# A vision tower with experts: edge products from high and low parts, and a new order of the side steps

### What is the reference?

```
gray  = 0.2989 R + 0.587 G + 0.114 B                       # 256 x 256 per image
edge  = (|gray * sx| + |gray * sx.T|) / 2                  # two 3 x 3 Scharr filters, zero padding
h     = concat(cls_tok, edge)                              # 257 rows of 256
h     = h + windowed_attention(layernorm(h)) @ W_out       # 16 heads of 16, window 128
y     = layernorm(h)
x     = y + causal_attention(rope, rmsnorm(y) * ln1) @ wo  # 16 query heads, 4 key and value heads
x     = x + sum of the 2 best of 8 experts (silu(h w1) * (h w3)) w2, h = rmsnorm(x) * ln2
out   = h + x
```

### Which lines change?

The grey image is split in a high part (`gray_h`, a copy by ScalarE into float32r) and a low part (`gray_l`, a subtraction on VectorE), the band matrices likewise, once at the start. A filter's product is now high x high + low x high + high x low: nine float32r matmuls for the three dx, and one edge matmul over 70 rows of `halo_rows` that hold the three products in rows 0, 32 and 64 onwards. The six halo DMAs move three rows each. `gray`, the halo and both parts have one buffer in place of one for each slot. The grey image of an image is made in the run before its filters (table `IMAGE`), and its load is issued one or two runs sooner. `qk1` is split into `q1`, `lq1`, `k1`, `lk1` (projection and low part of queries, of keys); the VectorE shares of `o1`, `o2`, `out1`, `out2`, `qk2`, `lgt` and `rank` become steps of their own (`n1`, `n2`, `sum2`, `sum3`, `low2`, `choose`, `drank`). All side tables have new positions. `FIRST` gets the same steps, with a new table `LATE_IMAGE`. The expert stage and its arithmetic are not touched.

```diff
-        EDGES = {3: ["gray"], 8: ["conv0"], 12: ["conv1"], 14: ["sum1"]}
-        FRONT = {2: ["norm1"], 6: ["tr_y1"], 8: ["qk1"], 11: ["v1"]}
-        MIDDLE = {1: ["o1"], 4: ["tr_o1"], 5: ["out1"], 6: ["norm2"], 7: ["hn"], 9: ["tr_y2"], 10: ["qkv2"],
-                  11: ["rope"], 13: ["qk2"]}
-        BACK = {1: ["o2"], 4: ["tr_o2"], 5: ["out2"], 7: ["xn"], 9: ["tr_x"], 10: ["lgt"], 13: ["rank"],
-                15: ["scatter"]}
+        EDGES = {7: ["conv0", "conv1"], 9: ["sum1"]}
+        FRONT = {4: ["norm1", "tr_y1"], 6: ["q1", "lq1", "k1"], 9: ["lk1"], 15: ["v1"]}
+        MIDDLE = {2: ["o1", "n1"], 4: ["tr_o1"], 5: ["out1", "sum2"], 6: ["norm2"], 7: ["hn"], 8: ["tr_y2"],
+                  10: ["qkv2"], 13: ["rope"], 15: ["qk2", "low2"]}
+        BACK = {2: ["o2"], 3: ["n2"], 4: ["tr_o2", "out2"], 5: ["sum3"], 6: ["xn"], 7: ["tr_x"], 10: ["lgt"],
+                11: ["choose"], 13: ["rank"], 15: ["drank", "scatter"]}
+        IMAGE = {4: ["gray", "gray_h"], 7: ["gray_l"]}
...
         BODY = (run((0, 0, 1), (1, 0, 0), (0, 1, 1),
-                    [(0, 1, KEYS[1]), (2, 0, LOAD), (0, 0, BACK), (1, 1, FRONT), (1, 1, QUERIES[0])])
+                    [(0, 1, KEYS[1]), (0, 0, BACK), (1, 1, FRONT), (2, 0, IMAGE), (1, 1, QUERIES[0])])
                 + run((1, 0, 0), (0, 1, 1), (1, 1, 0),
                       [(1, 1, KEYS[0]), (2, 1, LOAD), (1, 0, MIDDLE), (2, 0, EDGES), (1, 0, QUERIES[1])])
                 + run((0, 1, 1), (1, 1, 0), (1, 0, 1),
-                      [(1, 0, KEYS[1]), (0, 1, BACK), (2, 0, FRONT), (2, 0, QUERIES[0])])
+                      [(1, 0, KEYS[1]), (0, 1, BACK), (2, 0, FRONT), (2, 1, IMAGE), (2, 0, QUERIES[0])])
                 + run((1, 1, 0), (1, 0, 1), (2, 0, 0),
-                      [(2, 0, KEYS[0]), (1, 1, MIDDLE), (2, 1, EDGES), (1, 1, QUERIES[1])]))
+                      [(2, 0, KEYS[0]), (3, 0, LOAD), (1, 1, MIDDLE), (2, 1, EDGES), (1, 1, QUERIES[1])]))
...
+                for row, part in ((0, gray_h), (32, gray_h), (64, gray_l)):
+                    sp.dma_start(halo_rows[row:row + 3, 1].bitcast(F32), three(part[P - 1:P, 0, :].bitcast(F32)))\
+                        .then_inc(sem(f"halo{s}"), 16)
+                    sp.dma_start(halo_rows[row + 3:row + 6, 0].bitcast(F32), three(part[0:1, 1, :].bitcast(F32)))\
+                        .then_inc(sem(f"halo{s}"), 16)
...
+            def gray_high(i, s):
+                act.wait_ge(sem("gray_raw"), i * 2 + s + 1)
+                act.activation(gray_h[:], gray_raw[:], ACT.Copy).then_inc(sem("gray_high"), 1)
...
-                    pe.matmul(gbank(i, s, f"conv{f}")[:], band[:, f, dx], z.gray[:, :, dx:dx + HW],
-                              start=(dx == 0), stop=False)
+                    for m, (w, part) in enumerate(((band_h, gray_h), (band_l, gray_h), (band_h, gray_l))):
+                        pe.matmul(gbank(i, s, f"conv{f}")[:], w[:, f, dx], part[:, :, dx:dx + HW],
+                                  start=(dx == 0 and m == 0), stop=False)
...
-                pe.matmul(gbank(i, s, f"conv{f}")[:], edgew[:, f], z.halo[:], start=False, stop=True)\
+                pe.matmul(gbank(i, s, f"conv{f}")[:], edgew[:, f], halo_rows[:], start=False, stop=True)\
                     .then_inc(sem("g_written"), 1)
...
+            link(dve.tensor_copy(band_h[:], band_raw))
+            link(dve.tensor_tensor(band_l[:], band_raw, band_h[:].bitcast(F32), ALU.subtract))
+            dve.wait_ge(sem("edgew"), 16 * 12)
+            link(dve.tensor_copy(edgew[:], edgew_raw))
+            link(dve.tensor_tensor(edgew[32:38], edgew_raw[32:38], edgew[32:38].bitcast(F32), ALU.subtract))
...
+            def gray_low(i, s):
+                dve.wait_ge(sem("gray_high"), i * 2 + s + 1)
+                dve.tensor_tensor(gray_l[:], gray_raw[:], gray_h[:].bitcast(F32), ALU.subtract).then_inc(sem("gray"), 1)
```

More of the change, by code:

```diff
@@ L208, in vit_tower @@
         kst.append(sb(A, "kst1", [P, NKV, KC], F32R))
+        gray_raw = sb(A, "gray_raw", [P, NT, HW + 2])
+        gray_h = sb(A, "gray_h", [P, NT, HW + 2], F32R)
+        gray_l = sb(A, "gray_l", [P, NT, HW + 2], F32R)
+        halo_rows = sb(A, "halo", [70, NT, HW], F32R)
         yf = sb(A, "yf", [P, NT, D])
@@ L305, in run @@
             return mixed
-        FIRST = ([(1, 0, x) for x in ("gray", "cls_norm", "conv0", "cls_turn", "conv1", "cls_qkv", "sum1", "norm1",
-                                      "cls_keys", "tr_y1", "qk1", "queries0", "keys0", "v1", "cls_rest")]
+        FIRST = ([(1, 0, x) for x in ("gray", "gray_h", "gray_l", "cls_norm", "conv0", "cls_turn", "conv1", "cls_qkv", "sum1", "norm1",
+                                      "cls_keys", "tr_y1", "q1", "lq1", "k1", "lk1", "queries0", "keys0", "v1", "cls_rest")]
                  + lead((1, 0, 0))
@@ L363, in steps @@
                 for ahead, s, stage in part.order:
-                    if stage in stages:
+                    if stage in stages and (i + ahead) * 2 + s < B:
                         stages[stage](i + ahead if ahead else i, s)
@@ L479, in _, with three @@
                 for side in range(2):
[L480 to L481 removed]
+                    for row in range(3 * side, 70, 32):
+                        dst = edgew_raw[row:row + 3, f, (P - 1) * side:(P - 1) * side + 1]
+                        sp.dma_start(dst, scharr[f, 0, 2 * side, :].unsqueeze(1)).then_inc(sem("edgew"), 16)
             load(0, 1)
             sp.wait_ge(sem("cleared"), CLEARED_FRONT)
+            def three(row):
+                return bass.AP(row.tensor, row.offset, [list(row.ap[0]), [1, 3], [1, HW]])
             def halo(i, s):
[L486 removed]
                 sp.wait_ge(sem("gray"), i * 2 + s + 1)
[L488 to L490 removed]
+                for row, part in ((0, gray_h), (32, gray_h), (64, gray_l)):
[3 more added lines that the diff above has]
+                        .then_inc(sem(f"halo{s}"), 16)
             def store(i, s, a):
@@ L541, in _ @@
                              for a in range(2) for n in range(QUADS)}
-            go_through(sp, {"scatter": gate_up_weights, "load": load, "gray": halo, "xn": residual,
-                            "qk1": lambda i, s: store(i, s, 0), "qk2": lambda i, s: store(i, s, 1),
+            go_through(sp, {"scatter": gate_up_weights, "load": load, "gray_l": halo, "xn": residual,
+                            "lk1": lambda i, s: store(i, s, 0), "low2": lambda i, s: store(i, s, 1),
                             "queries0": lambda i, s: queries(i, s, 0), "queries1": lambda i, s: queries(i, s, 1),
@@ L1277, in gray @@
                 dve.wait_ge(sem(f"xin{s}"), 32 * (i + 1))
-                g = z.gray[:, :, 1:HW + 1]
-                wait_met(dve, sem(f"halo{s}"), 96 * i)
+                g = gray_raw[:, :, 1:HW + 1]
                 dve.tensor_scalar(g, z.xin[:, :, 0], GRAY[0], None, ALU.mult).then_inc(*made(s, "g1"))
@@ L1510, in _ @@
             share = {"cls_norm": lambda i, s: class_norm(), "cls_keys": lambda i, s: class_keys(),
-                     "cls_rest": lambda i, s: class_rest(), "gray": gray, "sum1": sum1, "norm1": norm1, "qk1": low1, "out1": sum2, "norm2": norm2,
-                     "hn": norm3, "rope": rope_first, "qk2": low2, "out2": sum3, "xn": norm4, "lgt": choose,
-                     "rank": rank}
+                     "cls_rest": lambda i, s: class_rest(), "gray": gray, "gray_l": gray_low, "sum1": sum1, "norm1": norm1, "lq1": low_q1, "lk1": low_k1, "sum2": sum2, "norm2": norm2,
+                     "hn": norm3, "rope": rope_first, "low2": low2, "sum3": sum3, "xn": norm4, "choose": choose,
+                     "drank": rank}
             for a in range(2):
-                share[f"o{a + 1}"] = lambda i, s, a=a: outputs(i, s, a)
+                share[f"n{a + 1}"] = lambda i, s, a=a: outputs(i, s, a)
                 for n in range(PAIRS):
```

66 lines of the change are left out of this document (36 added, 30 removed).

### What does the profiler show before the change?

One profiled execution on the slowest core, in us unless ns is written; L12 is line 12 of the kernel. 1 busy time (PEld: TensorE's weight loads), 2 busy tenths in 40 slices (PEclk: granted clock), 3 DMA queues, 4 the chain that ended last, 5 costly groups with the idle time before them and its releaser, 6 DMA issues.

```text
span 1699.6 us, 28730 instructions
## 1 busy us (share of the span) xinstructions
PE 1401.3 (82%) x9447; PEld 1056.1 (62%) x9448; DVE 881.2 (52%) x3126; ACT 543.0 (32%) x981; POOL 399.4 (23%) x552
## 2 busy tenths in 40 slices
PE   2576688898898988989988989885607999999994
PEld 0354466667567666666676676664406888888883
DVE  3333366667566666666675666663472333333331
ACT  0121233433334334334343343432242222222221
POOL 6000112121221121221212211211151333333332
PEclk9687899999999999999999999997658999999997
DMA  3222324225234333433342342321344223323224
GB/s 112 75 70 52 98 68 140 80 81 152 69 90 135 95 96 99 125 103 99 100 128 74 109 118 75 97 69 48 121 166 135 47 50 50 50 50 50 50 50 118
DMA packets 74721, 152.65 MB, mean 90 GB/s; under 512 B 14953, under 2 KB 53498, under 8 KB 70202
## 3 DMA queue, kind: packets, MB, share of 16 engines
q1 hardware_dynamic: 60314, 130.76, 26.7%
q0 software_dynamic: 14304, 20.53, 6.5%
HBM read 96.99 MB, written 56.27 MB: 90 GB/s over the span
## 4 chain that ended last, share of the span: by engine, by line
PE 57%; DVE 15%; DMA 10%; issue 5%; ACT 5%; SPq 4%; POOL 3%; POOLq 0%; DVEq 0%; ACTq 0%
PE bank L1114 6%; PE unit L1114 5%; PE bank L929 5%; PE bank L897 5%; DMA qst<-mT 4%; PE bank L979 4%; PE bank L919 3%; PE unit L1003 3%; PE unit L1129 3%; PE bank L1129 3%; PE bank L1016 3%; ACT prob L756 3%; SPq L509 3%; DVE mx L1320 3%; DMA qd<-qhl 2%
## 5 line engine op out<-in xcount | busy, mean ns | idle before, releaser
L756 ACT ACTIVATE prob<-unit 128x768 f32<-128x768 f32 x256 | 207.2, 809 | 170.8 <-PE unit L1006 163.4
L1004 PE MATMUL unit<-qst,kst 128*128 128x256 f32 x512 | 199.5, 419 | 0.0
L1003 PE MATMUL unit<-mask_t,identb 128*128 128x384 bf16 x512 | 172.6, 337 | 11.6 <-DMA qst<-mT 9.5
L1320 DVE TENSOR_REDUCE mx<-unit 128x2 f32<-128x512 f32 (+1 forms) x256 | 174.9, 683 | 4.3 <-PE unit L952 4.3
L941 PE MATMUL bank<-mask_s,identb 128*128 128x260 bf16 x256 | 73.4, 287 | 108.3 <-DVE mx L1316 68.5
L952 PE MATMUL unit<-kst,qst 128*128 128x256 f32 (+1 forms) x512 | 161.9, 375 | 0.0
L951 PE MATMUL unit<-mask_s,identb 128*128 128x256 bf16 (+1 forms) x512 | 140.3, 292 | 17.0 <-DVE mx L1320 10.4
L411 POOL TENSOR_TENSOR idle<-small 128x1 f32<-128x1 f32 x159 | 29.9, 188 | 430.4 <-DVE pos L1508 174.2
L979 PE MATMUL bank<-prob,v 128*17 128x256 f32 (+1 forms) x2048 | 111.3, 336 | 9.9 <-ACT prob L756 8.3
L897 PE MATMUL bank<-gray,band 128*128 128x512 f32 x192 | 91.3, 612 | 32.6 <-DVE gray L1285 32.6
L687 POOL DMA_INDIRECT acc<-yo,orow x72 | 112.6, 1564 | 11.8 <-issue 2.5
(11 more groups left out here) (257 smaller groups left out, 2881.3 us busy)
## 6 DMA issues: line engine op xcount, KB each, us to landing
qst<-qd SPq DMA_DIRECT2D x128, 256.0 KB
kst<-kd SPq DMA_DIRECT2D x64, 258.0 KB, 5.9
qd<-qhl SPq DMA_DIRECT2D x32, 512.0 KB, 2.8
xin<-in_x SPq DMA_DIRECT2D x32, 384.0 KB, 5.2
xt<-hs SPq DMA_DIRECT2D x72, 132.0 KB, 2.1
kd<-khl SPq DMA_DIRECT2D x16, 516.0 KB, 2.9
w13l<-in_w SPq DMA_DIRECT2D x4, 2048.0 KB, 14.1
kst<-kd SPq DMA_DIRECT2D x64, 64.5 KB, 3.1
```

The source lines that it names most:

```text
L756: act.activation(prob[p % 4][:], unit[1][:, :, 0:TC], ACT.Exp).then_inc(sem("exp"), 1)
L1003: pe.matmul(o[:, 0:TC], identb[:], mask_t[:, a], start=True, stop=False)
L1004: pe.matmul(o[:, 0:2 * P], kst[a][:, key_place(n, a), 2:P + 2], qst[a][:, n], start=False, stop=False)
L1320: dve.tensor_reduce(z.mx[:, 1, heads], far[:, :, skip:KC], AX.X, ALU.max).then_inc(sem("max"), 1)
```

### How fast was the old version?

| | |
|---|---|
| median of the runs | 1702.34 us (1700.65 to 1703.93) |
| the profiled execution | 1701.2 us, its span 1699.6 us |
| granted TensorE clock, mean | 0.939 of full speed |
| TensorE busy in matmuls | 1401.3 us (82%) |
| TensorE weight loads | 1056.1 us (62%) |
| VectorE busy | 881.2 us (52%) |
| ScalarE busy | 543.0 us (32%) |
| GpSimd busy | 399.4 us (23%) |
| filters on the grey image (L897) | 91.3 us in 192 matmul records |

### What happened to the run time?

Faster: a run takes 6.1% less time than it did.

The changed kernel took **1598.51 us** (median of 4 runs, 1592.26 to 1600.62) where the kernel before took 1701.49 (4 runs beside them): the ratio is 0.939, 95% interval 0.936 to 0.943. The forecast was 1602 us with a range of 1578 to 1660. The profiled execution took 1600.62 us, its span is 1598.8.

A forecast was written before the change was run, and what follows sets the result against it. TensorE taken as nearest to the bound, with 10.4 us of stalls an image. Work 53.7 plus stalls 5.3 made 59.0 for 66.75; 1701.2 - 104 = 1597, with allowances 1602 us, range 1578 to 1660.

The forecast's parts named there:

- Filters: Attention stage: ten float32r matmuls of 0.233 us, 2.33 us a filter for 3.63, 2.6 us less an image.
- (c): Rival on the filters: weight loads show, 0.42 us a matmul, 61 us more, 1663 us; chance 0.03.
- (d): Rival on the filters: the change does not bring single passes, 0.86 us a matmul, 1800 us; chance 0.02.
- The body: Twelve images at 59.0 us for 66.75: 92 us less, per image 2.6 by products and 5.1 by order.
- (a): Rival: the order gains nothing, new waits replace those removed, only the products count: 1664 us; chance 0.2.
- (b): Rival: stalls nearly vanish, 1.5 us an image, rows land early and copies overlap: 1556 us; chance 0.1.
- The waits foreseen in run A: TensorE waits: `out2` for its copy 0.85 us, `mt` for low keys 0.75, `st` for rows 1.6; stalls 4.0 in all.
- Run B: Part of each image with both filters behind `out1`: 1.3 us of stalls where about 5.3 were.
- `gray_l` hidden: VectorE's extra 0.7 us an image costs nothing in run A, beside `q1` and `k1`.
- Start and `FIRST`: Ahead of the body: start +1.6 us for splitting matrices and image, `FIRST` -12, the first filter's 1 us counted once.
- `LAST` and behind: Runs without filters after the body: -2, -1 in each other run, +2 for later `qk2`, together -3 us.
- (e): Slower rival: the wait for rows behind `queries` grows; gain gone at 9.3 us, 1734 us at 12; chance 0.03.

The follow-up runs named there:

- e1: The new float32r filter products with the order of side steps of before, against the kernel before: 1680.00 us, ratio 0.985.
- e8: The changed kernel with the subtraction that makes `gray_l` done twice, one after the other: 1602.43 us, ratio 0.940.
- c_after: The changed kernel itself, run again as the measure for the runs beside it: 1597.05 us.
- e2: The new order alone, against the changed kernel: filters multiply only the float32 image with the old weights; 1636.55 us, ratio 0.960.
- e5: The changed kernel with the low part of the keys at position 7 in place of 9 and `gray_l` at 6: 1605.69 us, ratio 0.943.
- e6: The changed kernel with `out2` and `sum3` at position 5, `out2` behind `st` of pair 2: 1662.76 us, ratio 0.976.
- e13: The changed kernel with `queries1` behind `mt1`'s rows, low keys at 7, store kept at 9, `tr_y1` between `st` and later `out2`: 1567.17 us, ratio 0.921.

### Why was the prediction right, and where its steps were off?

- **Filters.** Ten matmuls 0.233 us apart: right (4.70 us a pair for 4.66). That a product with a new weight each time costs no more, by the expert rows, is now shown for the strided image too: nine of them take 2.14 and 2.10 us in the chain. Rivals (c) and (d), some 8 and 17 us for the pair, are out. The Trainium skill, TensorE: Matmul & The Clock Gate, Part 3 (what overlaps and what doesn't), allows the overlap of a load only in another group of rows; the trace of this kernel does not agree: weights and image lie on all 128 rows here (128*128), a filter's load took 188 ns, and the distance stays 0.233.
- **The body.** 91.8 us for the 92 forecast; the split into 2.6 by products and 5.1 by order was tested apart: 2.06 in the old order and 5.2 alone. So rival (a), an order that gains nothing, is out, and so is (b), as the foreseen waits are there. That the products were worth less in the old order (e1, 27 us for 38) is a miss: I gave each saved microsecond of TensorE in full, where a TensorE that comes sooner stands longer before the same rows or copy.
- **The waits foreseen in run A.** `out2` behind its copy: 0.69 for 0.85. `mt` for the low keys: 0.68 for 0.75. `st` for the rows: 1.6 forecast; it measures 0.9 to 1.7, 1.2 on average, in ten images of the body, and 3.42 and 2.45 in the other two. Their places were all right. What the prediction lacks is that the last can be twice as long, in the first image above all, and that TensorE is slow behind it there: the first two images took 3.4 and 1.4 us more than the later ones, 5 us together. The body came out to 0.2 us by luck, as the period had been put 0.3 us too long, 4 us in twelve images.
- **Run B.** Forecast 1.3 us of stalls. The waits for the maxima, 41.4 us before, are gone from the list. The weight loads of `pv` wait 0.31 and 0.32 us for an exponential, at 342.38 and 360.82, and that of the last `st` 0.31 at 363.58: the places and sizes of the forecast. `qk2` was to wait 0.3 us for `rope` (0 to 0.9): it started at 364.45 right behind `st7`, no wait. VectorE's pass beside GpSimd took 0.74 us where it took 1.15. The halves of the step still overlap (GpSimd 359.83 to 363.2, VectorE 361.35 to 363.6), only later ones of GpSimd's than before, and the wait was 0 all the same. GpSimd's first pass, which now lies ahead of VectorE's, took 0.87 us where it took 1.17 beside it. The Trainium skill, SBUF — State Buffer, Who interferes with whom, lets a VectorE instruction with two inputs in SBUF contend with a GpSimd instruction that reads SBUF. The trace agrees in that both engines' passes are shorter where fewer of them coincide; that one stands still for the whole of the other's instruction it does not show, as their records overlap in both kernels.
- **`gray_l` hidden.** Shown by e8; what hides it is the `st` and the turn behind `q1` and `k1`, not these two.
- **Start and `FIRST`.** 8.2 us shorter where some 9.4 was the sum (-12 for `FIRST`, +1.6 for the start, and the first filter's 1 us counted once). The start itself cost 2.2 for 1.6: the band's copies and subtractions 2.4 us, but the second filter, which I had priced at full clock, took 3.88 us from 41.63 on, its matmuls 0.43 us apart. I read that as half clock, by the distance alone: the view of stretches gives 1.00 there. In c_after, the same kernel again, it took 2.41 us from 41.23, with 0.233 between its matmuls, and the first query projection started at 49.53 in place of 51.40. So this part differs by 1.9 us between two executions of one kernel. In the first profile the second filter stands behind the wait for the halo (TensorE in order of time, changed kernel):

```profile
40.76 0.79 PE L922 MATMUL bank<-halo,edgew 70*128 70x512 f32 x1 [1.11 <-DMA halo<-gray_l]
...
41.63 0.77 PE L918 MATMUL bank<-gray_h,band_h 128*128 128x512 f32 x1
```

  `FIRST`, from the first query projection (51.40 for 49.18) to that of the body, became 10.5 us shorter where some 11 were forecast, but not by the forecast's parts. In e1, the products alone, it is 215.3 us long for 215.6: of the 7.8 us of products there (2.6 for three images) 0.3 arrive. TensorE waits longer in other places: 1.35 us for `gray_l`, which is new, 2.75 for the halo where it was 1.90, 3.90 for maxima where it was 2.50; the rest was not taken apart. In e2, the order alone, `FIRST` is 9.1 us shorter, where I gave the order 4. Two errors, nearly equal: luck.

  One term that I had put at nothing, `LATE_IMAGE`, costs some 4 us: the six issues of its halo stand in SP's queue ahead of the next image's queries. The chain of work of the changed kernel, from the first halo issue to the landing of these queries:

```profile
194.20 0.74 SPq L501
...
200.80 5.24 DMA qst<-qd
```

  From the end of the low keys to the start of this transfer it is 7.2 us, 3.4 before, and TensorE waits 12.57 us ahead of its next `s`, 8.85 before. The runs bear this out: e2, which has `LATE_IMAGE`, waits 12.6 us there, and e1, which has none, 9.08.
- **`LAST` and behind.** 0.8 us where 3 were forecast; not taken apart.
- **The slower rival (e)**, a growing wait for the rows, did not happen. Its mechanism, another transfer ahead of the rows in SP's queue, is what e5 shows, for 16 us. What a longer wait costs shows in e6: 1.8 us more of it an image, and by the estimate there another 2.2 by the slow clock. So it would decide sooner than at the 9.3 us that I had worked out, since I took a microsecond of wait for a microsecond of time. Where it decides was not measured.

The sum without its allowance was 1597 us for the profiled execution, which took 1600.62: 1 us less was won ahead of the body and 2 less behind it. The 4 us allowed for small waits of the body that the walk misses were not needed there. That the total comes so close all the same is in part chance.

### What carries over to other kernels?

Walk the order of steps on every engine and every queue with measured distances, and count each short pair of one engine beside a long step of another: that gave here the value of an order in the body to some per cent, and it was worth about twice the cheaper products (5.2 us an image for 2.1 to 2.9). A step in a list may name work of several queues; when it is moved, ask of each queue what it now stands ahead of (e5: a store ahead of rows cost 16 us; `LATE_IMAGE`: a halo ahead of queries; e13: a copy behind `gray_h`). And look at what covers a wait before moving it away: the work that seems to wait (`out2`) can be what hides the larger wait behind it.

### What did the runs show of the hardware?

- Whether TensorE's clock falls behind a stall isn't told by the stall alone. Behind waits of 3.42 and 3.60 us it was down. But a wait of 2.07 us in c_after had it down to 0.71 in the next stretch, and one of 2.45 us in the changed kernel's first profile left it at 1.00. In the 5 us ahead of these stretches TensorE was busy 2.93 us and 2.55 us. First c_after, then the changed kernel:

```profile
378.00:383.00 5.00, 5.00 (x18) 4.05 (x18) 2.62 (x8) 0.65 (x2) 0.00 (x0) 0.71 0.02 7
```

```profile
730.72:735.72 5.00, 5.00 (x33) 4.45 (x32) 3.00 (x11) 2.07 (x5) 0.00 (x0) 1.00 0.12 40
```

- A filter's last matmul has only 70 rows of 128, and takes the same 0.233 us.
- The landing of two small rows on SP's queue took 3.98 us behind the transfers of queries and 2.90 behind the store and the halo.
- Two executions of one kernel differ at the start: the second filter took 3.88 us in one and 2.41 in the other. The view of stretches gives a granted clock of 1.00 for both, so the rows don't show the cause.
